# A six-layer decoder on one core: row turns, an output addition and the order of causal scores and weighting are moved

**Profiler page.** How to read it: one execution, slowest core, us unless ns; L and a number is a source line. 1 busy time by engine, 2 the same in 40 slices (tenths; PEclk the granted TensorE clock), 3 DMA queues, 4 the chain that set the end, 5 groups by cost and what they waited for, 6 DMA issues and landing times.

```text
span 510.6 us, 8998 instructions
## 1 busy us (share of the span) xinstructions
PE 487.3 (95%) x3156; PEld 416.5 (82%) x3156; DVE 309.5 (61%) x877; ACT 282.0 (55%) x599; POOL 158.2 (31%) x226
## 2 busy tenths in 40 slices
PE   3999999999999999998899999999999999999997
PEld 2787888889888888787787787777767788999996
DVE  5367878777688787733536767686788323652111
ACT  1346676765566766556346555556455347474442
POOL 4225333433533436511532534445351010100000
PEclk9999999999999999999999999999999999999999
DMA  8900000000000021002600000000000000000000
GB/s 217 311 25 1 1 2 1 1 2 1 0 1 2 2 61 33 0 2 75 185 1 1 21 22 23 0 22 22 21 1 2 1 1 1 1 0 22 1 1 22
DMA packets 17586, 14.18 MB, mean 28 GB/s; under 512 B 2915, under 2 KB 14469, under 8 KB 17541
## 3 DMA queue, kind: packets, MB, share of 16 engines
q1 hardware_dynamic: 17541, 13.60, 9.8%
HBM read 13.07 MB, written 0.52 MB: 27 GB/s over the span
## 4 chain that ended last, share of the span: by engine, by line
PE 76%; DVE 12%; ACT 6%; issue 3%; POOL 2%; DMA 1%; DVEq 0%; ACTq 0%; POOLq 0%
PE psum L1334 66%; PE psum L1520 6%; DVE pT_lo L1119 3%; PE psum L1566 3%; DVE neg_max L1096 2%; ACT pT_hi L774 2%; PE psum L1345 1%; DVE xhat L880 1%; ACT h_full L646 1%; DVE bn L869 1%; ACT probs L765 1%; DVE x L1064 1%; POOL rstd L448 1%; DMA x<-x_dram 1%; ACT L646 1%
## 5 line engine op out<-in xcount | busy, mean ns | idle before, releaser
L765 ACT ACTIVATE probs<-psum,neg_max 128x592 f32<-128x592 f32 (+4 forms) x128 | 82.2, 643 | 84.6 <-DVE neg_max L1096 84.4
L1096 DVE TENSOR_REDUCE neg_max<-psum 128x1 f32<-128x592 f32 (+4 forms) x128 | 80.0, 627 | 39.3 <-PE psum L1334 38.0
L492 POOL TENSOR_SCALAR probs<-probs,rdenom 128x589 f32<-128x589 f32 x64 | 49.0, 765 | 93.3 <-DVE rdenom L1113 93.3
L1334 PE MATMUL psum<-k_hi,q_hi 128*128 128x296 f32 (+1 forms) x192 | 70.5, 367 | 2.2 <-ACT probs L765 1.9
L1119 DVE TENSOR_TENSOR pT_lo<-psum,pT_hi 128x512 fp32r<-128x512 f32 (+1 forms) x80 | 53.1, 681 | 25.9 <-ACT pT_hi L774 25.6
L646 ACT ACTIVATE h_full<-psum,M_b 128x512 f32<-128x512 f32 x64 | 43.7, 688 | 45.3 <-PE psum L1334 44.6
L1334 PEld LDWEIGHTS psum<-M_w,h_full 128*128 128x128 f32 x512 | 62.1, 192 | 2.7
L1334 PE MATMUL psum<-M_w,h_full 128*128 128x128 f32 x512 | 62.3, 275 | 0.0
L1334 PE MATMUL psum<-k_hi,q_lo 128*128 128x296 f32 (+1 forms) x192 | 58.6, 305 | 0.0
L1334 PE MATMUL psum<-k_lo,q_hi 128*128 128x296 f32 (+1 forms) x192 | 58.6, 305 | 0.0
L1334 PE MATMUL psum<-z_hi,w_hi 128*128 128x512 f32 x120 | 55.9, 466 | 0.9 <-ACT h_full L646 0.8
(11 more groups left out here) (240 smaller groups left out, 930.5 us busy)
## 6 DMA issues: line engine op xcount, KB each, us to landing
M_w<-M_w_dram SPq DMA_DIRECT2D x8, 256.0 KB, 2.8
F_W1e<-F_W1e_dram SPq DMA_DIRECT2D x4, 256.0 KB, 2.8
F_W2e<-F_W2e_dram SPq DMA_DIRECT2D x4, 256.0 KB, 3.1
x<-x_dram SPq DMA_DIRECT2D x2, 256.0 KB, 3.1
X_WqT<-X_WqT_dram SPq DMA_DIRECT2D x1, 512.0 KB, 7.5
X_WkT<-X_WkvT_dram SPq DMA_DIRECT2D x1, 512.0 KB, 8.8
X_WvT<-X_WkvT_dram SPq DMA_DIRECT2D x1, 512.0 KB, 5.6
X_Wo<-X_Wo_dram SPq DMA_DIRECT2D x1, 512.0 KB, 6.8
```

The costliest lines, as they stand in the source:

```text
L492: g.tensor_scalar(probs[hd.p][:, i, 0:S + C], probs[hd.p][:, i, 0:S + C], rdenom[:, hd.p, i:i + 1], 1.0, ALU.mult, ALU.mult).then_inc(prob ...
L765: a.activation(dst, src, ACT.Exp, bias=neg_max[:, hd.p, i:i + 1], accum_out=sums[:, hd.p, i:i + 1]).then_inc(exp_done, 1)
L1096: v.tensor_reduce(neg_max[:, hd.p, i:i + 1], scores, axes, ALU.max, negate=True).then_inc(max_ready, 1)
L1334: return nc.tensor.matmul(out, lhsT, rhs, start=start, stop=stop, skip_group_check=True)
```

**Starting point.**

| what | before |
|---|---|
| median of 3 runs | 512.22 us (511.79 to 513.49) |
| profiled execution, its own time | 512.39 us |
| its span | 510.6 us |
| TensorE busy | 487.3 us (95%) |
| VectorE busy | 309.5 us (61%) |
| ScalarE busy | 282.0 us (55%) |
| GpSimd busy | 158.2 us (31%) |
| granted TensorE clock | 1.00 |
| TensorE busy, 220 to 240 us and 240 to 260 us | 18.42 and 18.23 of 20 us |
| TensorE busy, 280 to 320 us | 40.00 of 40 us |
| TensorE busy, 320 to 400 us | 76.34 of 80 us |
| TensorE waited for `uT`, 218 to 400 us | 1.5 us in 3 waits |

**Computes.**

```python
x = x + attn0(layernorm(x))            # A: 16 small heads, rows scaled by their norm
x = x + xattn0(ctx, layernorm(x))      # X: 8 heads over 512 rows + 77 context rows
x = x + ffn0(layernorm(x))             # F: main + 2 chosen of 8 experts
x = x + attn1(layernorm(x))            # D: 8 causal heads, one key/value head
x = x + xattn1(layernorm(x), ctx, ctx, mask)   # E
x = x + ffn1(layernorm(x))             # M: 8 experts, 2 gates a row

# ffn0
main = gelu(x @ W1m + b1m) @ W2m + b2m
logits = mean(x, axis=1) @ w_gate + b_gate     # picks 2 experts for a batch
h = gelu(einsum('bnd,bkdh->bknh', x, W1g) + b1g)
eo = einsum('bknh,bkhd->bknd', h, W2g) + b2g
out = a * main + (1 - a) * einsum('bk,bknd->bnd', gate_w, eo)

# attn1
scores = where(causal, q @ k.T * scale, min)   # per head
attn = softmax(scores) @ v
out = concat_heads(attn) @ Wo
```

**Patch.** Four things move; no computation is added or taken out.

- The turn of batch 1's feed-forward rows and that of batch 0's causal rows stand one chunk later, and their splits too.
- GpSimd's addition of the expert bias rows becomes a piece of its own, `F_bias`; for batch 1 it stands behind the causal layer's statistics.
- In a causal head, VectorE adds the output of the head before right after the first maximum, ahead of `start`; it stood after the fourth maximum.
- TensorE's third weighting stands ahead of the third and last scores, these two in a row, and `middle` behind both, on all engines; the reciprocals stand ahead of `middle`.

```diff
-    12: [("split", "F", 0), ("F_gate", 0)], 14: [("F_split", 0, 0)], 15: [("F_split", 0, 1)]}
+    12: [("split", "F", 0), ("F_gate", 0)], 14: [("F_split", 0, 0)], 15: [("F_split", 0, 1), ("F_bias", 0)]}
...
-    ("x_add", "X", 1), ("stats", "F", 1), ("chunk", 3), ("hat", "F", 1), ("chunk", 4), ("turnx", "F", 1),
-    ("chunk", 5), ("split", "F", 1), ("F_gate", 1), *chunks(6, 10), ("F_split", 1, 0), ("chunk", 10),
-    ("F_split", 1, 1), ("chunk", 11), ("F_out", 0), ("chunk", 12), ("stats", "D", 0), ("chunk", 13), ("hat", "D", 0),
-    ("chunk", 14), ("turnx", "D", 0), ("chunk", 15), ("split", "D", 0), ("chunk", 16), ("keys", "D", 0),
+    ("x_add", "X", 1), ("stats", "F", 1), ("chunk", 3), ("hat", "F", 1), ("chunk", 4), ("chunk", 5),
+    ("turnx", "F", 1), ("chunk", 6), ("split", "F", 1), ("F_gate", 1), *chunks(7, 10), ("F_split", 1, 0), ("chunk", 10),
+    ("F_split", 1, 1), ("chunk", 11), ("F_out", 0), ("chunk", 12), ("stats", "D", 0), ("F_bias", 1), ("chunk", 13),
+    ("hat", "D", 0), ("chunk", 14), ("chunk", 15), ("turnx", "D", 0), ("chunk", 16), ("split", "D", 0), ("keys", "D", 0),
...
-                if k:
-                    pool.wait_ge(f_bias_s, 2 * b + 2)
-                    add_row(b, f_bias[:, b], "F")
+
+            def f_add_bias(b):
+                pool.wait_ge(f_bias_s, 2 * b + 2)
+                add_row(b, f_bias[:, b], "F")
...
@@ ScalarE, causal heads
+                exp_scores(gh + 1, 3) if more else follow(do, D_FILL[3])
                 follow(do, middle)
-                exp_scores(gh + 1, 3) if more else follow(do, D_FILL[3])
...
@@ VectorE, causal heads
                     max_scores(gh + 1, 0)
+                if gh % H:
+                    d_add(gh - 1)
                 follow(do, start)
...
                     max_scores(gh + 1, 2)
-                follow(do, middle)
                 if more:
                     max_scores(gh + 1, 3)
-                if gh % H:
-                    d_add(gh - 1)
-                if more:
                     reciprocals(gh + 1, 0)
+                follow(do, middle)
                 follow(do, end)
...
@@ TensorE, causal heads
                 d_turn(gh, 3)
+                d_weigh(gh, 2)
                 scores(gh + 1, 2) if more else follow(do, D_FILL[2])
+                scores(gh + 1, 3) if more else follow(do, D_FILL[3])
                 follow(do, middle)
-                d_weigh(gh, 2)
-                scores(gh + 1, 3) if more else follow(do, D_FILL[3])
                 follow(do, end)
```

More of the change, by code:

```diff
@@ L555, in x_bias @@
                 g.tensor_copy(causal_bf[:], const("causal", P)).then_inc(bf_ready, 1)
-            do = {"stats": norm, "F_main": f_main, "F_gate": f_gate, "F_split": f_split, "X_bias": x_bias,
+            do = {"stats": norm, "F_main": f_main, "F_gate": f_gate, "F_split": f_split, "F_bias": f_add_bias, "X_bias": x_bias,
                   "E_o": e_o_piece, "E_s": e_beta}
```

**Predicted.** The prediction took TensorE, busy 95% of the span, as the bound; 512.2 less 3.2 us of feed-forward waits and 1.3 us in the causal heads gave 507.7 us, between 506.3 and 510.0.

**Effect.** The edit cost 0.73% of the run time.

| what | before | after |
|---|---|---|
| median | 512.00 us (4 runs, 511.19 to 513.49) | 515.98 us (4 runs, 515.15 to 516.50) |
| ratio of after to before | | 1.0073, 95% interval 1.0053 to 1.0094 |
| profiled execution, its own time and span | 512.39 and 510.6 us | 515.15 and 513.3 us |
| granted TensorE clock, mean | 1.00 | 0.996 |

What follows compares the result with a forecast made beforehand.

Steps and rivals of the forecast that it cites:

- TensorE bounds the kernel and only its waits can be given back: Whole kernel: TensorE is busy 95% of the span at full clock, so the change can only return its listed waits.
- One more chunk covers the first wait: First feed-forward stage, before batch 1's turn: a chunk of 1.59 us more ahead of it covers TensorE's 1.47 us wait.
- The expert rows' gate comes at nearly the same moment: Feed-forward stage: the missing wait pays for the added chunk, so the loads behind the gate are not later.
- The second wait shrinks by another 1.59 us: Before the turn of the causal layer's batch 0: TensorE's 1.77 us wait shrinks by one more chunk, 1.59 us.
- Both waits should go: First feed-forward stage: TensorE's waits for normalised rows, 1.47 and 1.77 us, both vanish, minus 3.2 us.
- behind the normalisation: Feed-forward stage: GpSimd's row addition of 1.28 us leaves the chain ahead of the causal turn's wait and moves after the normalisation.
- The waits for the output addition go: Causal heads: TensorE's 0.9 us of waits should mostly go, as the addition runs right after its projection.
- About as much new wait, near 1 us: Causal heads with late pieces at their start: the early 1.12 us addition delays maximum, turned copy and third weighting or last scores.
- a loss in all 15 heads: Causal heads, strongest opposite case: early addition delays the turned copy 0.3 us per head, 4.5 us, ending at 513.5; slower: 0.03.
- cost some 0.3 us more: Causal heads: late exponentials, behind scores that come one piece later, add some 0.3 us.
- Saves two changes of operand type per head, ... some 1 us: Causal heads: weighting ahead of both scores saves two changes of 0.05 us each per head, some 1 us over 15 heads.
- The causal pieces at the end ... give 0.6 us: End of the causal stretch: with the output addition out of their way, these pieces give 0.6 us.

**Why the prediction was wrong.**

The prediction was 507.7 us, 4.5 us faster; measured was 3.7 us slower. The main cause is that both halves moved work on engines that were not the bottleneck into places where it delays what TensorE waits for. In the feed-forward layer GpSimd's work came beside VectorE's and stretched it: TensorE's wait before it turns the causal layer's rows grew from 1.77 to 3.15 us, its clock fell behind it, and the stretch lost 1.43 us in the traces where 3.2 us were to be gained. In the causal heads VectorE's addition and the late pieces came in front of what TensorE's next scores and projections need: that stretch lost 2.13 us where 1.3 us were to be gained.

- **TensorE bounds the kernel and only its waits can be given back: right.** Plain causal heads last 7.20 to 7.22 us in all versions.
- **One more chunk covers the first wait, 1.47 us before the turn of batch 1's feed-forward rows: right.** The wait is gone from the changed kernel, and the turn is made without idle time.
- **"The expert rows' gate comes at nearly the same moment": right.** VectorE computes it 8.62 us behind its last addition of the cross attention before and 8.66 us after.
- **"The second wait shrinks by another 1.59 us": wrong, one chunk was counted twice.** TensorE has one chunk more ahead of the second turn, that of the causal layer's rows (1.59 us), and has lost the first wait (1.47 us), so it gets there hardly later than before: it ran out of work 21.80 us behind VectorE's last addition of the cross attention before, and 21.84 us after. Only an earlier end of the chain could shrink the second wait, and the row addition taken out of it gives 1.28 of the 1.77 us. Some 0.5 us would have been left in the best case; 0.58 us were left when both overlaps were taken out.
- **"Both waits should go", the second one: wrong, and the failed step.** The chain that ends this wait, GpSimd's second split and normalisation and VectorE's rows, was held at its durations of before, less the row addition. In the changed kernel it runs over VectorE, whose instructions are longer: the pair that scales the second expert's weights and adds its bias takes 1.26 and 1.38 us for 0.49 and 0.35 us, the normalised rows 2.05 us for 1.11 us, since GpSimd now works at the same time. Counted from the cross attention's last addition, the rows start 0.49 us later and take 0.94 us more, and the wait grew from 1.77 to 3.15 us. With the bias rows held back until VectorE's rows were written, the rows took 1.11 us again and the kernel 511.00 us instead of 512.90; with the second split held back as well, the wait was 0.58 us and the kernel 509.54 us, 2.8 us faster than before. So most of the gain was there, and the overlap took it. The moment at which the second expert's load lands differs by up to 0.6 us between the traces, which is small against the 1.8 us by which the pair got longer. The trace of the kernel before already showed the overlap: the first expert's pair took 1.30 and 1.38 us beside GpSimd's first split. The Trainium skill, page "SBUF — State Buffer", section "Who interferes with whom", says that VectorE and GpSimd share one pair of ports to the memory: a VectorE instruction in a two-port mode, or one with two inputs there beside a GpSimd instruction that reads there, contends with GpSimd, and in the two-port case whoever issues first holds the pair for the whole instruction while the other is blocked. The traces agree that the two engines get in each other's way: VectorE's 1.26 us instruction began 0.11 us behind a GpSimd one of 1.08 us and ended 0.29 us after it. By the starts on record they do not bear out the order: with the feed-forward part alone VectorE's record began 0.05 us ahead of GpSimd's, and VectorE's instruction took 1.37 us and GpSimd's its usual 1.04 us.
- **The lower clock was in no term of the sum.** After 3.15 us of idle time the granted clock was 0.50 from 254 to 256 us, and two pieces of TensorE's work took 1.7 us longer; after 2.05 us, in the profile of the kernel with the bias rows held, it stayed at 1.00. So that kernel gained 1.9 us by the medians (2.9 us in the traces, from the cross attention's last addition to the first causal projection) from a group of instructions that was 0.94 us shorter. The kernel before has such losses in some executions too: 9 of 30 had a mean clock of 0.996 or 0.997 and were 1.7 us longer than the other 21.
- **Moving the row addition "behind the normalisation" was half true.** It left GpSimd's chain, 1.28 us, and ran beside VectorE's half of the same normalisation, which took 0.94 us more.
- **The waits for the output addition go: right.** They were 0.9 us and are not in the trace after.
- **"About as much new wait, near 1 us" for the early addition: mis-sized.** Alone it cost 1.38 us net from first to last projection, the 0.9 us of relief already counted, and the timed run 2.0 us (0.40%). In head 28 it stands with the cross attention's three pieces ahead of the second maximum, 1.1 us on top of their 3 us, and TensorE waited 1.2 us for the last scores' bank (1.6 us in the changed kernel), against 0.21 us before. In heads 17, 18, 20 and 21 it cost 0.2 to 0.3 us each by a path the prediction did not look at: second maximum, next query, GpSimd's split of it, next head's first scores, which had less than 0.2 us of slack (before, the split ended at 285.15 us in head 17 and the scores began at 285.32; after, at 286.14 and 286.29). The prediction had looked at the turned copy and at a loss in all 15 heads; heads 19 and 23, without such a piece, lost nothing.
- **The late exponentials "cost some 0.3 us more": mis-sized.** The order of weighting and scores alone cost 2.21 us from first to last projection, all of it in heads with middle pieces: these pieces used to stand between the third and the last scores and filled the time until the bank was free, and now they come late themselves (+0.6 us in head 25, +0.9 in 26, +0.9 in 28).
- **"Saves two changes of operand type per head, ... some 1 us": wrong.** With the new order alone the plain heads last 7.20 us against 7.22. Fifteen heads give at most 0.3 us. By its own figures the term was 1.5 us (two changes of 0.05 us in 15 heads), and the causal terms as written add up to 1.2 us and not 1.3.
- **"The causal pieces at the end ... give 0.6 us": wrong.** TensorE's third weighting now stands ahead of the first fill chunk and waits 1.01 us for a copy that ScalarE makes behind a table load of 1.28 us; head 30 is 0.55 us longer and head 31 only 0.22 us shorter.

The two causal parts do not add up: 1.38 and 2.21 us alone, 2.10 us together. They delay the same thing in head 28, which lasts 9.50, 9.51 and 9.40 us in the three, and in head 26 the early addition leaves VectorE free sooner for the late pieces: 10.78 us with the order alone, 10.32 us with both. The feed-forward part alone and the causal part alone lost 1.65 and 2.10 us in the traces, near the 3.56 us of both; by the timed ratios they lost 0.5 and 2.0 us, less than the 3.7 us of both, but the intervals of the two parts reach 1.4 and 3.2 us. The ratio compares with executions of the kernel before of which 9 in 30 were at a lower mean clock themselves; against the other 21, the feed-forward part's 9 executions at a lower mean clock are 1.43 us longer. Open is where in the executions without a trace the clock fell, and why it falls in some executions of a kernel and not in others.

**What to carry to other kernels.**

When a wait of the bounding engine is to be covered by other work, write down the chain that ends it with what each engine does at the same time: an instruction's time from a trace holds only beside the neighbour it had there. Look in the trace of before for the same pair of instructions already side by side. Follow the bounding engine to each of its waits: a piece put ahead of two waits moves the second only by what the first did not use up. Closing a wait moves the releases of buffers earlier, and with them work of other engines that had a hole to run in; a wait added on an idle engine can then be worth more than one removed. Before moving work ahead in an engine with 40% idle time, list everything behind it until the next thing that the bounding engine needs, in the heads with the most late pieces, not in the plain ones.

**What the runs showed of the hardware.**

- The same VectorE instruction of 128x512 fp32 with one tensor input took 0.49 us alone and 1.26 us when it began 0.11 us behind a two-input instruction on GpSimd; one of 128x128 with two tensor inputs took 0.35 and 1.38 us. The normalised rows, 1.11 us, took 2.05 us. A VectorE instruction whose record began 0.05 us ahead of GpSimd's was stretched as well, to 1.37 us.
- In the profiled executions TensorE's granted clock fell to 0.50 behind 3.15 and 3.34 us of idle time in the middle of a kernel that is 95% busy, and did not behind 1.77 and 2.05 us; each fall cost about 1.7 us. In executions without a trace the mean clock also differs within one kernel: 9 of 30 of the kernel before had 0.996 or 0.997.
- Two alternations fewer between fp32 and fp32r groups on TensorE, in a head of 7.22 us, changed it by 0.02 us.
